# Silu as tanh on ScalarE and a multiply-add on VectorE, in a transformer layer on eight cores

## The diff under test

ScalarE computes tanh(x/2) of the gate in place of silu(x). VectorE then forms (tanh(x/2) + 1) * x in place, which is 2 silu(x), reading the gate from its PSUM bank a second time. The factor 2 is taken out in the scale of the Hadamard eviction, which goes from 0.125 to 0.0625. The gate's bank is free for the next tile after VectorE's operation (vSi), where it was free after ScalarE's (aSi). VectorE's operation stands at piece 4 of the tile, the tanh where the silu was, at piece 3.

```diff
@@ tensor, hidden()
                     if n > 0:
-                        e.wait_ge(aSi, n)
+                        e.wait_ge(vSi, n)
@@ vector
+            def silu(n):
+
+                e.wait_ge(aTh, n + 1)
+                e.scalar_tensor_tensor(out=sSil[:, n % 2, :], in0=sSil[:, n % 2, :], scalar=1.0,
+                                       in1=pU[:], op0=ALU.add, op1=ALU.mult).then_inc(vSi, 1)
+
             def product(n):
                 e.wait_ge(tG, n + 1)
-                e.wait_ge(aSi, n + 1)
+                e.wait_ge(vSi, n + 1)
@@
+                elif kind == "f" and k == 4:
+                    silu(u)
                 elif kind == "f" and k == NF - 1:
                     product(u)
@@ scalar
-            def silu(n):
+            def tanh(n):
                 e.wait_ge(tU, n + 1)
                 if n >= 2:
                     e.wait_ge(vMu, n - 1)
-                e.activation(out=sSil[:, n % 2, :], in_=pU[:], func=AF.Silu).then_inc(aSi, 1)
+                e.activation(out=sSil[:, n % 2, :], in_=pU[:], func=AF.Tanh,
+                             scale=0.5).then_inc(aTh, 1)
@@
                 e.activation(out=sHe[:, n % 4, :], in_=pH, func=AF.Copy,
-                             scale=0.125).then_inc(aH, 1)
+                             scale=0.0625).then_inc(aH, 1)
@@
                 elif kind == "f" and k == 3:
-                    silu(u)
+                    tanh(u)
```

More of the change, by code:

```diff
@@ L577, in _attention_and_hidden @@
         tH = S("p3_tH")
-        aSi = S("p3_aSi")
+        aTh = S("p3_aTh")
         aH = S("p3_aH")
+        vSi = S("p3_vSi")
         vMu = S("p3_vMu")
```

## The computation

```python
# x: (4, 4096, 2048); 16 heads of 128; hidden width 8192
xn = layernorm(x)
q, k, v = split_heads(xn @ w_qkv);  q = q * 128 ** -0.5
attn = softmax(where(causal_mask, -max, q @ k.T))
a = (attn @ v) @ w_out
up_gate = einsum('bsd,hd->bsh', xn, W1)
up_lin  = einsum('bsd,hd->bsh', xn, W3)
hidden  = fwht(silu(up_gate) * up_lin)     # Walsh-Hadamard over the 8192, divided by sqrt(8192)
out = x + a + einsum('bsh,dh->bsd', hidden, W2)
```

## Where the time went without the edit

| | before |
|---|---|
| times of three runs | 5939.9, 6681.8, 6682.1 us |
| profiled execution | 5930.1 us, span of the slowest core 5928.5 us |
| busy share of the span | PE 87%, DVE 26%, ACT 39%, POOL 3% |
| stage with attention and hidden tiles | about 1300 to 4740 us of the span |
| in it, 2000 to 3000 us | PE busy 814 us, DVE 357 us, ACT 576 us, granted clock 0.92 |
| in it, 3000 to 4000 us | PE busy 812 us, DVE 364 us, ACT 579 us, granted clock 0.93 |
| last stage, 4800 to 5928 us | PE busy 1109 us of 1128 us, granted clock 0.99 |

### Profiler output for the unedited kernel

One profiled execution on the slowest core, in us unless ns is written; L12 is line 12 of the kernel. 1 busy time (PEld: TensorE's weight loads), 2 busy tenths in 40 slices (PEclk: granted clock), 3 DMA queues, 4 the chain that ended last, 5 costly groups with the idle time before them and its releaser, 6 DMA issues.

```text
span 5928.5 us, 73776 instructions; the slowest of 8 cores (5906.0 to 5928.5 us)
## 1 busy us (share of the span) xinstructions
PE 5134.0 (87%) x26496; PEld 2439.0 (41%) x26496; DVE 1560.1 (26%) x2545; ACT 2314.0 (39%) x3339; POOL 160.8 (3%) x303
## 2 busy tenths in 40 slices
PE   5999999978888888888888888888888789999999
PEld 2444444434333443433433434343444334444444
DVE  3222221004333333333333333333333300000000
ACT  1133332116555555555555555555555510000000
POOL 0001110000000000000000000000000000000000
PEclk9999999989999999999999999999999999999999
DMA  9289887233323323323333322332332254364333
GB/s 201 77 174 177 173 183 156 83 96 68 77 48 76 71 50 74 71 54 70 77 76 77 71 57 68 77 69 56 70 77 48 51 191 128 107 202 146 110 109 94
DMA packets 311231, 583.86 MB, mean 98 GB/s; under 512 B 23776, under 2 KB 212320, under 8 KB 281952
## 3 DMA queue, kind: packets, MB, share of 16 engines
q0 software_dynamic: 41264, 201.44, 21.1%
q1 hardware_dynamic: 269616, 377.69, 19.9%
HBM read 637.86 MB, written 150.99 MB: 133 GB/s over the span
## 4 chain that ended last, share of the span: by engine, by line
PE 74%; ACT 10%; DVE 6%; issue 5%; DMA 4%; SPq 0%; ACTq 0%; another core or an unknown queue 0%; DVEq 0%
PE p3pG L754 15%; PE p4pF L1071 14%; PE p3pU L754 10%; PE pMM L277 7%; PE pMM L268 6%; PE p3pTT L722 5%; DVE sNM L791 5%; PE p3pO L734 4%; PE p3pS L704 4%; PE pMM L287 4%; PE p4pF L1079 4%; ACT L920 3%; ACT sP L885 3%; ACT sHe L926 2%; ACT sSil L920 1%
## 5 line engine op out<-in xcount | busy, mean ns | idle before, releaser
L791 DVE TENSOR_REDUCE sNM<-p3pS 128x1 f32<-128x1024 f32 (+3 forms) x640 | 680.0, 1063 | 2022.0 <-PE p3pS L704 1118.6
L754 PE MATMUL p3pG<-sXc,sW 128*128 128x512 bf16 x4096 | 1105.1, 418 | 0.0
L754 PE MATMUL p3pU<-sXc,sW 128*128 128x512 bf16 x4096 | 1012.6, 380 | 7.3 <-DMA sXc<-XNT 7.2
L722 PE MATMUL p3pTT<-cIdB,sP 128*128 128x128 bf16 x4352 | 373.9, 229 | 631.3 <-ACT sHe L926 612.0
L1071 PE MATMUL p4pF<-sW,sH 128*128 128x512 bf16 x4096 | 889.0, 380 | 25.1 <-DMA sW<-W2F 25.1
L885 ACT ACTIVATE sP<-p3pS,sNM 128x1024 bf16<-128x1024 f32 (+3 forms) x640 | 631.0, 986 | 612.5 <-DVE sNM L791 588.2
L754 PEld LDWEIGHTS p3pG<-sXc,sW 128*128 128x128 bf16 x4096 | 437.6, 107 | 567.1 <-issue 201.2
L722 PEld LDWEIGHTS p3pTT<-cIdB,sP 128*128 128x128 bf16 x4352 | 297.6, 102 | 844.3 <-issue 759.4
L1071 PEld LDWEIGHTS p4pF<-sW,sH 128*128 128x128 bf16 x4096 | 401.4, 98 | 511.3 <-issue 30.7
L754 PEld LDWEIGHTS p3pU<-sXc,sW 128*128 128x128 bf16 x4096 | 399.2, 98 | 448.0 <-issue 12.4
L885 ACT ACT_TABLE_LOAD x236 | 302.8, 1283 | 548.9 <-DVE sNM L791 546.8
(11 more groups left out here) (56 smaller groups left out, 2779.8 us busy)
## 6 DMA issues: line engine op xcount, KB each, us to landing
sW<-w POOLq DMA_DIRECT2D x128, 1024.0 KB, 8.2
sW<-W2F SPq DMA_DIRECT2D x128, 512.0 KB, 3.9
sX<-xf SPq DMA_DIRECT2D x32, 1024.0 KB, 10.2
sW2ld<-w POOLq DMA_DIRECT2D x128, 256.0 KB, 6.5
W2F<-sW2ev SPq DMA_DIRECT2D x128, 256.0 KB, 6.1
HS<-sHe SPq DMA_DIRECT2D x256, 128.0 KB, 1.8
sH<-HS SPq DMA_DIRECT2D x32, 1024.0 KB, 6.8
VS<-sVst SPq DMA_DIRECT2D x128, 128.0 KB, 6.0
```

The costliest lines, as they stand in the source:

```text
L722: ins = e.transpose(pTT[:, sub, 128 * i:128 * (i + 1)], sP[l][:, i, 128 * jb:128 * (jb + 1)], d.cIdB[:])
L754: ins = e.matmul(p[:], sW13[:, v % 3, c0:c0 + 128], sXc[:, c, dc, :], start=(dc == 0), stop=(dc == NDC - 1))
L791: e.reduce_max(sNM[:, l, i, s:s + 1], pS[B % 2][:, 0:width(l, i, s)], axis=AX.X, negate=True).then_inc(vNM, 1)
```

## Measured

Change in run time: -6.1%.

The changed kernel took 5,580.9 and 5,583.6 us, against 5,939.9 and 5,944.2 us for the kernel before: a ratio of 0.939, with a 95% interval of 0.935 to 0.944. The profiled execution fell from 5,928.5 to 5,582.1 us of span, 346 us.

What follows compares the result with a forecast made beforehand. TensorE was taken to set the pace in the attention-and-hidden stage, idling almost only for ScalarE's eviction. 5,930 - 157 - 130 + 15 = about 5,650 us; predicted 5,640 us, between 5,470 and 5,800, faster by over 2% with 0.87.

Steps and rivals of the forecast that it cites:

- the condition of the forecast: In the attention-and-hidden stage: if tanh and exp share a table, about 485 loads, 622 us of ScalarE, go.
- 157 us for loads on TensorE's path: Attention-and-hidden stage: one table load counted in every second wait on the eviction, 123 x 1.28 = 157 us gained.
- a charge of 15 us for VectorE: VectorE's 256 new multiply-adds, 177 us in all at 0.69 us each, were charged 15 us in the sum.
- the clock's term: Stage's granted clock about 0.92, some 270 us lost; shorter waits should win back half or more, say 130 us.
- a case of 5,350 us: Opposite error: loads also delay exps ahead of the other waits and the clock stays full; 315 and 270 us go.
- The strongest way to the other side: No shared table, or VectorE blocked on tanh delays reductions ahead of exps: some 6,020 us; slower given 0.04.

## Looking back

### Why the prediction was right about the cause and short on the size

The main cause of the gain (ratio 0.939, 346 us of the span) is that a table load of 1.28 us no longer stands in ScalarE's in-order queue between an exp and the eviction that TensorE waits for. In every second tile that wait fell from 3.67 to 2.25 us, 175 us in all, and TensorE's clock fell less often behind it (behind 22 of 123 such waits in place of 95), so that the same matmuls took 169 us less. It is shown by order alone: the kernel before, with all of its loads and ScalarE as busy as ever, took 5,552.6 us instead of 5,924.0 us when ScalarE did the eviction ahead of the load and the silu. And it is shown by a delay: two copies of 1.14 us, put ahead of the eviction in the changed kernel, brought the time from 5,580.9 to 5,816.4 us, and the same copies elsewhere in the queue left it at 5,575.8 and 5,607.2 us.

Point by point:

- That tanh and exp share a table was the condition of the forecast, and it holds: one load is left in the stage where there were about 500. With sigmoid in place of tanh, which brought the loads back, the kernel took 5,949 us.
- The forecast's sum was 157 us for loads on TensorE's path, 130 us for the clock and a charge of 15 us for VectorE, a gain of 272 us where the span fell by 346. The step that failed is the clock's term. The loss was put at 270 us, and half of it, 130 us, was taken as won back; no row showed the half. In the trace TensorE was at 1.2 GHz for 489.5 us of the stage before and for 102.9 us after. Half of the first, 245 us, is the most that it can have cost, and half of the difference, 193 us, the most that came back; TensorE's busy time for the same matmuls fell by 169 us. So some 70 to 80% of the loss came back and not half, and the term was short by 39 us or more, the largest of the misses.
- Only one of a tile's two loads, and that in every second tile, was counted on TensorE's path: 123 x 1.28 = 157 us. The waits on the eviction fell by 173.5 us (612.0 to 438.5 us), all of it in the kind counted. The difference is 0.14 us a wait. In the sampled tile before, the load began 0.02 us after the exp's accumulator read had ended; without a load the tanh began 0.1 us before that end, so a load also cost an overlap.
- TensorE's other waits in the stage fell by 16 us, most of them waits on VectorE's pair copy (18.6 to 6.1 us). The forecast had no term for them.
- The loads ahead of exps, 303 us of ScalarE, were left out of the sum, with a case of 5,350 us if they delayed the short waits too. They didn't: the short waits were 1.25 us with those loads and 1.27 us without.
- The 15 us charged for the multiply-add on VectorE did not appear: no wait of TensorE on it stands in the changed kernel's profile. Only with the loads back in the queue did it cost, 21.8 us.
- All of these misses made the forecast too small a gain; against them stand some 13 us that the rest of the kernel took longer. The forecast of 5,640 us was 59 us above the 5,581 us measured. Its base needs care too: it was worked out from the profiled execution of 5,930 us, against which it is a gain of 4.9%, with 6.1% measured. Set beside the median of the three times in hand, 6,681.8 us, the same 5,640 us would say a gain of 16%. A forecast given as a time holds only beside the execution from which it was worked out.
- The strongest way to the other side, VectorE blocked on the tanh and so delaying the exps, did not occur in a way that TensorE felt: VectorE waited 149.6 us for the tanh, and the waits of TensorE still fell.

What stays open is the split between wait and clock to better than some 20 us: 190 us of idle time and 169 us of busy time are read from one core of one execution each, and matmul ends in a trace are modelled. Whether VectorE's wait of 149.6 us for the tanh held up other work off TensorE's path was not taken apart. And the two changes together, tanh and the eviction first, were not run.

### What to carry to other kernels

A table load is not priced by its 1.28 us times its number, but by what stands behind it in the queue when another engine waits. Before rewriting a function to avoid the load, sort the waits by what the in-order engine did right before the awaited instruction; here the move of one instruction ahead of another won as much as the rewrite (5,552.6 us against 5,580.9 us), which took some 500 loads away. And a wait of TensorE is to be priced with the matmuls behind it: here 175 us less of waiting came with 169 us less of work at the lower clock.

### What the runs showed of the hardware that was not expected

Whether slow matmuls follow a wait goes with the wait's length, but not sharply. Of the waits on the eviction under 2 us none was followed by them in any of the runs; of those of 2.5 to 3 us, 14 of 61 in the changed kernel; of those of 3 to 3.5 us, 14 of 30 before, and of those over 3.5 us, 76 of 77. A wait of 2 to 2.5 us was followed by them 30 times of 62 in the kernel before with ScalarE's eviction put ahead of the load and the silu, so a shorter wait didn't always do better than a longer one elsewhere. What else decides it, these runs don't show.

A switch of tables cost its load and some 0.1 us more. In the timeline of the kernel before, the load of the sampled tile, which began at 3011.60 us and took 1.28 us, stands between these two lines:

```profile
3011.39 0.19 ACT L885 ACTIVATION_READ_ACCUMULATOR sP<-p3pS,sNM 128x1 f32 x1
...
3012.89 0.60 ACT L920 ACTIVATE sSil<-p3pU 128x512 f32<-128x512 f32 x1
```

Without the loads the waits behind them were 1.42 us shorter on the mean. The Trainium skill, "ScalarE: Activation LUTs", section "What ACT_TABLE_LOAD costs", gives 1283 ns for the load, which the trace shows too, and a drain of about 1380 ns beside it, 2.66 us a switch; the drain does not show here, and the measured 1.42 us decides.
